# Bringing the rows of a triangular inverse to their places from inside the stage that uses them

## The chip, the cores and the metric

The kernel runs on one core of a Trainium2 chip. The metric is the device time of one execution in microseconds (us), the median of several runs. TensorE (PE) does the matrix products, VectorE (DVE), ScalarE (ACT) and GpSimd (POOL) the rest; SyncE (SP) mainly starts DMA transfers, which ACT and POOL can start too.

## The reference, cut to what matters

Two blocks of a vision network run over x of 8 x 192 x 16 x 16. The change touches the first half of the first block: a DeltaNet layer that goes through each image in chunks of 16 tokens, with 12 heads.

```python
def step(S, inp):                       # one chunk of 16 tokens, all heads
    qi, ki, vi, bi = inp
    kk = jnp.einsum('bhid,bhjd->bhij', ki, ki)
    T = eye + jnp.where(strict, bi[..., :, None] * kk, 0.0)
    rhs = bi[..., None] * (vi - jnp.einsum('bhcd,bhde->bhce', ki, S))
    U = jax.scipy.linalg.solve_triangular(T, rhs, lower=True)
    qk = jnp.einsum('bhid,bhjd->bhij', qi, ki)
    O = jnp.einsum('bhcd,bhde->bhce', qi, S) + jnp.einsum('bhij,bhje->bhie', jnp.where(incl, qk, 0.0), U)
    S_new = S + jnp.einsum('bhcd,bhce->bhde', ki, U)
    return (S_new, O)
...
x = x + _L0_conv_ref(_ln_c(x), ...)      # the layer above
t = t + _L0_ffn_ref(_ln_t(t), ...)       # mixture of experts
x = x + _L1_conv_ref(_ln_c(x), ...)      # window attention
t = t + _L1_ffn_ref(_ln_t(t), ...)       # mixture of experts
```

The kernel inverts every T (a 16 x 16 unit triangle per chunk and head) once, ahead of the scan over the chunks.

## The kernel before, in words

The 2048 tokens are 16 tiles of 128 (`I = 16`, index `i`). The program is a sequence of stages, each a block in which every engine has its own instruction stream; at the end of a block all engines meet at a barrier. The stages are `front_stage`, `chunk_stage`, `scan_stage`, the first mixture of experts, the window attention, and the second mixture of experts.

`front_stage` normalizes x, projects it and forms the dot products of the keys. These go through small transfers (`A<-row`, L228, sixteen of 102 KB) into `A`, in which a partition holds one chunk: 128 chunks on 128 partitions. VectorE turns them into `NB` (L471) and does the substitution for all chunks at once (L480, L482), which leaves the inverses in `XT`, one chunk per partition. The chunk stage wants them the other way, one token per partition, in `Tn`. So 16 transfers `Tn<-XT` follow, one for each tile of 8 chunks: 96 KB each, from 8 partitions to 128, in runs of 768 bytes. SP starts the even ones (L231) and ACT the odd ones (L400) once the semaphore `inverse` is up, and SP waits for all sixteen at the end of its stream:

```python
            sp.wait_ge(inverse, 1)
            for i in range(0, I, 2):
                sp.dma_start(Tn[:, i, :], XT[8 * i:8 * i + 8, :, :, :].rearrange("p j h i -> p j (h i)")).then_inc(tn_loaded, 16)
            sp.wait_ge(tn_loaded, 16 * I)
```

Then come the barrier at the end of the block (its instructions carry L190), the clearing of the stage's semaphores with a second barrier (`free_sems`, L91), and `chunk_stage`.

`chunk_stage` loops over the 16 tiles. POOL gives out a few starting counts (`primed`, L525). On VectorE `expand(i)` (L644) reads `Tn[:, i]` and writes `Xp`; on TensorE `apply_t(i)` (L545) multiplies with it, `outer(i)` (L558, L563) forms the transition matrices and `apply_p(i)` (L575) the local outputs. VectorE takes the results: `MT` (L659), then `expand(i + 2)`, `mask_k(i + 2)` (L649), `NN` (L668) and `R` (L674). TensorE's loop is a hardware loop over pairs of tiles. SP has nothing to do in this stage: it goes straight to the barrier at its end (L502).

`MT` lies at a fixed address, 169888 (2048 bytes per tile and partition), and `NN` right behind it. `A`, `NB` and `XT` live in the front stage's own memory and are given up at its end.

Of the kernel before, what the change touches and what calls it, by code (L numbers as in the profile page):

```python
# [20 lines left out]
P = 128  # L21
B, D, L = 8, 192, 256
T = B * L
I = T // P
# [38 lines left out]

class Core:


    def __init__(self, nc, ctx):
        self.nc, self.ctx, self.sems = nc, ctx, []
# [110 lines left out]
            ins.then_inc(self.copied, 1)  # L179


def front_stage(c, x, weights, W, Wo, wo_in, coords, coords_in, qkv, beta, PT, Tn, bm):

# [4 lines left out]
    with ExitStack() as scope:  # L190
# [7 lines left out]
        kqn = c.sb("kqn", [P, 2, 2 * D], F32, scope)  # L198
        odd = c.sb("odd", [P, 2, D], F32, scope)
        row = c.sb("row", [P, RING, ROW], F32, scope)  # L200
        A = c.sb("A", [P, CH, ROW], F32, scope)
        NB = c.sb("NB", [P, CH, NH, CH], F32, scope)
        XT = c.sb("XT", [P, CH, NH, CH], F32, scope)
        minus = c.sb("minus", [P, D], F32, scope)
        prod = c.sb("prod", [P, 56 * NH], F32, scope)
        x_loaded = [c.sem(f"x_loaded{b}") for b in range(B)]
        row_sent = [c.sem(f"row_sent{s}") for s in range(RING)]
        (eye_set, consts, x_turned, x_copied, stats_done, std_ready, xn_ready, xn_turned, xn_copied, projected, taken,
         squared, summed, rooted, scaled, kq_turned, kq_taken, kq_done, odd_done, row_ready, kq_read, x_zero, nb_ready,
         placed, inverse, tn_loaded, bm_done, masks) = (  # L210
            c.sem(f"f_{n}") for n in (
                "eye_set", "consts", "x_turned", "x_copied", "stats_done", "std_ready", "xn_ready", "xn_turned", "xn_copied",
                "projected", "taken", "squared", "summed", "rooted", "scaled", "kq_turned", "kq_taken", "kq_done", "odd_done",
                "row_ready", "kq_read", "x_zero", "nb_ready", "placed", "inverse", "tn_loaded", "bm_done", "masks"))
        xc = c.tT
        block = scope.enter_context(nc.Block())
        X_BANK, XN_BANK, PROJ, KQT, KQ = 0, 2, 4, 0, 2
# [2 lines left out]
        @block.sync  # L220
        def _(sp):
            for b in range(B):
                for hf in range(2):
                    sp.dma_start(xc[0:HALF, hf, b * L:(b + 1) * L], x[b, hf * HALF:(hf + 1) * HALF].rearrange("c h w -> c (h w)"))\
                        .then_inc(x_loaded[b], 16)
            for i in range(I):
                sp.wait_ge(row_ready, i + 1)
                sp.dma_start(A[8 * i:8 * i + 8, :, :], row[:, i % RING, :]).then_inc(row_sent[i % RING], 16)  # L228
            sp.wait_ge(inverse, 1)
            for i in range(0, I, 2):  # L230
                sp.dma_start(Tn[:, i, :], XT[8 * i:8 * i + 8, :, :, :].rearrange("p j h i -> p j (h i)")).then_inc(tn_loaded, 16)  # L231
            sp.wait_ge(tn_loaded, 16 * I)

        @block.gpsimd
        def _(g):
# [128 lines left out]
        @block.scalar  # L364
        def _(a):
            for n, w in enumerate(weights):
                a.dma_start(W[:, :, n * D:(n + 1) * D] if n < 3 else W[:, :, 3 * D:], w.rearrange("(f c) o -> c f o", f=2))\
                    .then_inc(c.w0_loaded, 16)
            a.dma_start(Wo[:, :, :], wo_in.rearrange("(f c) o -> c f o", f=2)).then_inc(c.wo_loaded, 16)
            for w in range(2):  # L370
                a.dma_start(coords[w * WL:(w + 1) * WL, :], coords_in[:, w * WL // 2:(w + 1) * WL // 2]).then_inc(c.coords_loaded, 16)
            for i in range(I):
                a.wait_ge(x_turned, i + 1)
                a.copy(c.X[:, i, :], c.ps[:, X_BANK + i % 2, 0:D]).then_inc(x_copied, 1)
            a.wait_ge(stats_done, 1)
            a.activation(rstd[:, :], rstd[:, :], ACT.Sqrt).then_inc(std_ready, 1)
            for i in range(I):
                b0 = PROJ + 2 * (i % 2)
                a.wait_ge(projected, i + 1)
                a.activation(qkv[:, i, 0:2 * D], c.ps[:, b0, 0:2 * D], ACT.Silu)  # L380
                a.activation(qkv[:, i, 2 * D:3 * D], c.ps[:, b0 + 1, 0:D], ACT.Silu)
                a.activation(beta[:, i, :], c.ps[:, b0 + 1, D:D + NH], ACT.Tanh, scale=0.5).then_inc(taken, 1)
            a.wait_ge(summed, I + 1)
            a.activation(ss[:, :, :], ss[:, :, :], ACT.Sqrt).then_inc(rooted, 1)
            for i in range(I):
                a.wait_ge(kq_turned, i + 1)
                if i >= 2:
                    a.wait_ge(kq_done, i - 1)
                k = c.ps[0:HALF, KQT + i % 2, 0:2 * P].rearrange("c (f p) -> c f p", f=2)
                q = c.ps[0:HALF, KQT + i % 2, 2 * P:4 * P].rearrange("c (f p) -> c f p", f=2)  # L390
                for e in range(2):
                    a.activation(kq[:, i % 2, e, :, :], k, ACT.Copy, scale=c.par[0:HALF, e:e + 1])
                a.copy(kq[:, i % 2, 2, :, :], q).then_inc(kq_taken, 1)
            a.wait_ge(x_zero, 1)
            a.wait_ge(nb_ready, 1)
            for j in range(CH - 1):
                a.copy(XT[:, j, :, j + 1:], NB[:, j, :, j + 1:]).then_inc(placed, 1)
            a.wait_ge(inverse, 1)
            for i in range(1, I, 2):
                a.dma_start(Tn[:, i, :], XT[8 * i:8 * i + 8, :, :, :].rearrange("p j h i -> p j (h i)")).then_inc(tn_loaded, 16)  # L400

        @block.vector
        def _(v):
# [87 lines left out]
    return g * 4 + f * 2 + e  # L491


def chunk_stage(c, qkv, PT, Tn, bm, MT, NN, RT):

# [4 lines left out]
    with ExitStack() as scope:  # L502
# [13 lines left out]
        Y0 = c.XN  # L516
        block = scope.enter_context(nc.Block())
        sl = lambda r: slice(r * 32, r * 32 + 32)

        @block.gpsimd  # L520
        def _(g):
# [117 lines left out]
        @block.vector  # L639
        def _(v):  # L640
            def expand(i):
                if i >= 2:
                    v.wait_ge(wu_done, i - 1)
                v.tensor_tensor(Xp[:, i % 2, :, :, :], Tn[:, i, :].rearrange("p (h m) -> p h m", h=NH).unsqueeze(2).to_broadcast([P, NH, 2, CH]),  # L644
                                bm[:, i, :, :].unsqueeze(3).to_broadcast([P, NH, 2, CH]), ALU.mult).then_inc(xp_ready, 1)

            def mask_k(i):
                for e in range(2):
                    ins = v.tensor_scalar(Km[:, i % KM, e, :], qkv[:, i, D:2 * D], c.par[:, e:e + 1], None, ALU.mult)  # L649
                ins.then_inc(km_ready, 1)  # L650

            v.wait_ge(primed, 1)
            expand(0)
            mask_k(0)
            expand(1)
            mask_k(1)
            for i in range(I):
                v.wait_ge(mn_done, i + 1)
                v.tensor_tensor(MT[:, i, :, :], c.ps[0:HALF, MNB:MNB + 4, 0:P],  # L659
                                c.bmask[0:HALF, :].unsqueeze(1).to_broadcast([HALF, 4, P]), ALU.mult).then_inc(m_taken, 1)  # L660
                if i + 2 < I:
                    expand(i + 2)
                    mask_k(i + 2)
                elif i + 2 == I:
                    v.tensor_copy(spare[:, 7:8], c.par[:, 0:1]).then_inc(xp_ready, 1)
                v.wait_ge(ne_done, i + 1)
                n_part = c.ps[0:HALF, MNB:MNB + 4, P:2 * P].rearrange("c r (a m) -> c r a m", a=2)
                v.scalar_tensor_tensor(NN[:, i, :, :, :].rearrange("c r x d -> c r (x d)"), n_part[:, :, 1, :], c.par[0:HALF, 1:2],  # L668
                                       nt[:, i % 2, :, :],
                                       ALU.mult, ALU.add).then_inc(mn_taken, 1)  # L670
                v.wait_ge(pw_done, i + 1)
                if i:
                    v.wait_ge(rt_done, i)
                v.tensor_tensor(R[:, i % 2, :], qkv[:, i, 0:D], c.ps[:, PWB, 0:D], ALU.subtract).then_inc(r_ready, 1)  # L674
# [917 lines left out]

W2_AT, W1_AT, B2_AT = 133024, 169888, 219040
MT_AT, NN_AT = 169888, 202656


def program(nc, x, L0_conv_Wq, L0_conv_Wk, L0_conv_Wv, L0_conv_Wb, L0_conv_Wo, L0_ffn_router_w, L0_ffn_w1, L0_ffn_b1,
            L0_ffn_w2, L0_ffn_b2, L1_conv_Wq, L1_conv_Wk, L1_conv_Wv, L1_conv_Wo_w, L1_conv_Wo_b, L1_conv_rel_pos_bias,
            L1_conv_rel_coords, L1_ffn_gate_w, L1_ffn_gate_b, L1_ffn_w1, L1_ffn_b1, L1_ffn_w2, L1_ffn_b2, out):
    with ExitStack() as ctx:  # L1600
# [29 lines left out]
        with ExitStack() as s0:  # L1630
            Wo = c.sb("Wo0", [HALF, 2, D], F32, s0)
            coords = c.sb("coords", [P, WL // 2], I32, s0)
            with ExitStack() as s1:
                RT = c.tT
                bm = c.sb("bm", [P, I, NH, 2], F32, s1)
                Tn = c.sb("Tn", [P, I, D], F32, s1)
                PT = c.sb("PT", [P, I, NH, 32], F32, s1)
                qkv = c.sb("qkv", [P, I, 3 * D], F32, s1)
                held = len(c.sems)
                with ExitStack() as s2:  # L1640
                    W = c.sb("W0", [HALF, 2, 3 * D + NH], F32, s2)
                    beta = c.sb("beta", [P, I, NH], F32, s2)
                    front_stage(c, x, (L0_conv_Wq, L0_conv_Wk, L0_conv_Wv, L0_conv_Wb), W, Wo, L0_conv_Wo, coords,
                                L1_conv_rel_coords, qkv, beta, PT, Tn, bm)
                c.free_sems(held)
                chunk_stage(c, qkv, PT, Tn, bm, MT, NN, RT)
            picks = c.sb("picks", [P, WL // 2, NH], F32, s0)
            raw = c.sb("raw", [P, WL, NH], F32, s0)
            scan_stage(c, MT, NN, RT, Wo, first, coords, L1_conv_rel_pos_bias, picks, raw, bias)
# [43 lines left out]
```

## Time and profile before

| | |
|---|---|
| median of 3 runs | 765.95 us (765.41 to 766.38) |
| the profiled execution's own time | 768.76 us |
| its span, from the first to the last instruction | 767.0 us |
| PE, DVE, ACT, POOL busy | 586.0, 316.5, 266.4, 207.5 us |
| mean granted TensorE clock | 0.777 of full speed |

Times inside the kernel are counted from the start of the span. The 1.8 us between span and time lie before the first and behind the last instruction. The profiled execution took 2.8 us longer than the median of the runs.

### The profile page before, as it was taken

The page shows a single profiled execution, that of the slowest core. Times are in us where ns is not written, and L with a number is a line of the kernel's source. Part 1 is how long each engine was busy: PE and PEld are TensorE (multiplying, and loading weights), DVE is VectorE, ACT ScalarE, POOL GpSimd, SP SyncE. Part 2 cuts the span into 40 slices and gives each one's busy share as a digit, 9 for nine tenths or more (in the row PEclk, how much of TensorE's full clock was granted, in tenths as well). Part 3 has the DMA queues.
Part 4 walks back from the last instruction along what each step waited for, and adds up shares of the span by engine and source line. Part 5 has one row for each costly group of instructions (what it writes and reads, how often), then busy time and mean ns, then how long its engine had stood idle before and what let it go on. Part 6 is the DMA issues. An engine that isn't in the chain of part 4 may idle for free. (4 is left out here: it accounts for less than half of the span.)

```text
span 767.0 us, 28796 instructions
## 1 busy us (share of the span) xinstructions
PE 586.0 (76%) x12756; PEld 522.5 (68%) x12756; DVE 316.5 (41%) x832; ACT 266.4 (35%) x606; POOL 207.5 (27%) x266
## 2 busy tenths in 40 slices
PE   4986920169987889767999828999967579999982
PEld 3764720168877767657999816888857569899972
DVE  5444777126555434441111163678754501111102
ACT  4343420014434433221222223566643034434412
POOL 5334540001117730001334300223222023344320
PEclk9995875559995555556999955799985559999997
DMA  4000110300008580300111025910002001111115
GB/s 114 2 0 14 47 31 8 75 4 0 0 0 317 148 195 3 113 1 21 32 43 42 27 88 150 337 58 2 3 1 83 1 21 37 38 40 39 37 33 164
DMA packets 32168, 45.41 MB, mean 59 GB/s; under 512 B 4723, under 2 KB 25460, under 8 KB 32100
## 3 DMA queue, kind: packets, MB, share of 16 engines
q1 hardware_dynamic: 25044, 35.19, 15.2%
q0 software_dynamic: 4768, 7.87, 3.7%
q10 hardware_dynamic: 2288, 1.40, 0.8%
q8 instruction: 48, 0.79, 0.4%
q14 instruction: 20, 0.16, 0.1%
HBM read 30.46 MB, written 10.32 MB: 53 GB/s over the span
## 5 line engine op out<-in xcount | busy, mean ns | idle before, releaser
L1095 PE MATMUL ps<-xTb,w1sb 96*128 96x128 f32 (+1 forms) x552 | 68.3, 282 | 0.0
L1095 PEld LDWEIGHTS ps<-xTb,w1sb 96*128 96x128 f32 (+1 forms) x552 | 66.4, 198 | 0.1
L545 PE MATMUL ps<-KV,Xp 32*32 32x32 f32 x1632 | 19.4, 204 | 51.8 <-DVE Xp L644 50.9
L545 PEld LDWEIGHTS ps<-KV,Xp 32*32 32x32 f32 x1632 | 17.7, 115 | 55.8 <-issue 55.8
L155 PE MATMUL ps<-ident,XN 128*96 128x128 f32 x96 | 27.5, 425 | 28.5 <-DVE XN L130 28.5
L1105 PE MATMUL ps<-W,hTb 128*128 x276 | 48.5, 326 | 0.0
L1175 DVE TENSOR_TENSOR yob<-ps,b2b 128x192 f32<-128x192 f32 x23 | 8.2, 358 | 95.8 <-PE ps L1105 95.8
L1095 PE MATMUL ps<-xTa,W 97*128 97x128 f32 (+1 forms) x384 | 47.3, 281 | 0.0
L1095 PEld LDWEIGHTS ps<-xTa,W 97*128 97x128 f32 (+1 forms) x384 | 46.0, 197 | 0.1
L1147 ACT ACTIVATE hTb<-ps 128x768 f32<-128x768 f32 x23 | 18.6, 810 | 76.3 <-PE ps L1095 76.3
L1452 POOL TENSOR_TENSOR sc<-sc,wsm 128x768 f32<-128x768 f32 x16 | 23.5, 1471 | 78.3 <-DVE wsm L1538 78.3
L1105 PEld LDWEIGHTS ps<-W,hTb 128*128 128x128 f32 x276 | 44.4, 190 | 0.0
L1065 POOL DMA_INDIRECT y_b<-yob,invb x23 | 22.7, 987 | 76.2 <-DVE yob L1175 76.2
L155 PEld LDWEIGHTS ps<-ident,XN 128*96 128x96 f32 x96 | 18.7, 232 | 31.7 <-DVE XN L130 31.1
L1361 PE MATMUL ps<-tT,WT 96*96 96x128 f32 x256 | 38.7, 315 | 0.8 <-PEq L1194 0.8
L1128 ACT COPY w1sb<-W 97x1536 f32 x23 | 33.6, 1465 | 15.3 <-DVE expert_ofb L1009 15.2
L1361 PEld LDWEIGHTS ps<-tT,WT 96*96 96x96 f32 x256 | 34.8, 192 | 2.9 <-issue 1.6
L1055 POOL DMA_INDIRECT xdb<-xn_b,sourceb x23 | 22.4, 972 | 42.3 <-DVE invb L1013 35.6
L1105 PE MATMUL ps<-W,hTa 128*128 128x192 f32 x192 | 33.7, 326 | 0.0
L726 POOL DMA_INDIRECT picks<-in_L_conv_rel_pos_bias,coords x32 | 30.7, 960 | 9.7 <-issue 9.5
L1175 DVE TENSOR_TENSOR ysa<-ps,b2b 128x192 f32<-128x192 f32 x16 | 5.7, 358 | 64.8 <-PE ps L1105 64.8
L1105 PEld LDWEIGHTS ps<-W,hTa 128*128 128x128 f32 x192 | 30.9, 190 | 0.0
(281 smaller groups left out, 1341.8 us busy)
## 6 DMA issues: line engine op xcount, KB each, us to landing
W<-in_L_ffn_w SPq DMA_DIRECT2D x32, 576.0 KB, 17.6
A<-row SPq DMA_DIRECT2D x16, 102.0 KB
tT<-in_x SPq DMA_DIRECT2D x16, 96.0 KB, 3.7
b2b<-in_L_ffn_b SPq DMA_DIRECT2D x2, 768.0 KB, 17.1
y_a<-zeros SPq DMA_DIRECT2D x1, 1536.0 KB
xn_a<-XN SPq DMA_DIRECT2D x4, 384.0 KB, 2.5
XN<-y_a SPq DMA_DIRECT2D x4, 384.0 KB, 4.6
xn_b<-XN SPq DMA_DIRECT2D x4, 384.0 KB, 3.5
```

The costliest lines, as they stand in the source:

```text
L155: ins = pe.transpose(c.ps[0:HALF, i % 4, hf * P:(hf + 1) * P], c.XN[:, i, hf * HALF:(hf + 1) * HALF], c.ident[:, :])
L545: ins = pe.matmul(out[sl(r), h], Xp[sl(r), s, slot(h), :, :].rearrange("p e m -> p (e m)"), kv[sl(r), s, :, h, :], start=True, stop=True)
L726: g.indirect_dma_start(out=picks[:, m, :], out_offset=None, in_=table, in_offset=bass.IndirectOffsetOnAxis(ap=coords[:, m:m + 1], axis=0)) ...
L1055: g.indirect_dma_start(out=self.xd[:, s, :], out_offset=None, in_=self.xn_dram, in_offset=bass.IndirectOffsetOnAxis(ap=self.source[:, t:t ...
L1065: g.indirect_dma_start(out=self.y_dram, out_offset=bass.IndirectOffsetOnAxis(ap=self.inv[:, t:t + 1], axis=0), in_=self.yo[:, t % 2, :], i ...
L1095: ins = pe.matmul(c.ps[:, self.H_BANK + 2 * s + f // 3, (f % 3) * P:(f % 3 + 1) * P], w1, self.xT[0:K, s, hf, :], start=(hf == 0), stop=(h ...
L1105: ins = pe.matmul(c.ps[:, self.Y_BANK + s, 0:D], self.hT[:, s, f, :], W2[:, bass.ds(e * FC + f, 1), :], start=(f == 0), stop=(f == FC - 1))
L1128: a.copy(self.w1s[:, s, :, :], self.W1[:, bass.ds(2 * e, 2), :]).then_inc(self.w1_ready, 1)
L1147: a.activation(self.hT[:, s, :, :].rearrange("p (a f) t -> p a (f t)", a=2), c.ps[:, self.H_BANK + 2 * s:self.H_BANK + 2 * s + 2, 0:3 * P] ...
L1175: v.tensor_tensor(dst[:, s:s + 1, :], c.ps[:, self.Y_BANK + s:self.Y_BANK + s + 1, 0:D], self.b2[:, bass.ds(e, 1), :], ALU.add).then_inc(s ...
L1361: ins = pe.matmul(c.ps[0:HALF, QK, (2 * n + of) * P:(2 * n + of + 1) * P], WT[0:HALF, n, ci, of * HALF:(of + 1) * HALF], c.tT[0:HALF, ci, ...
L1452: g.tensor_tensor(sc[:, r, :, :], sc[:, r, :, :], sm[:, r, :].unsqueeze(2).to_broadcast([P, NH, WL]), ALU.mult).then_inc(p_ready, 1)
```

## The change

The transfers `Tn<-XT` are the same sixteen, but they are started in two places. In `front_stage` SP starts the transfers of tiles 0 and 2 and ACT that of tile 1, and nobody waits for them there. In `chunk_stage` SP has a stream of its own, which starts tiles 3 to 15. One semaphore for all transfers is replaced by eight (`TN_RING = 8`), used in turn: a transfer i of 8 or more waits until transfer i - 8 has landed. They are set up ahead of the stage, so they are not cleared between the two. `expand(i)` on VectorE waits for its own transfer.

As the source must now live on, `XT` gets a fixed address, 181568, inside the region of `MT`: it covers the tail of MT's tile 5 and tiles 6 to 11 (`OVER_XT = 5`). So ahead of its write of `MT[:, 5]` VectorE waits for all eight semaphores, that is, for all sixteen transfers. `A` moves to the bytes behind `XT`, over the end of `MT` and the start of `NN`.

```diff
+def send_tn(q, c, XT, Tn, i):
+    s = i % c.TN_RING
+    if i >= c.TN_RING:
+        q.wait_ge(c.tn_loaded[s], 16 * (i // c.TN_RING))
+    q.dma_start(Tn[:, i, :], XT[8 * i:8 * i + 8, :, :, :].rearrange("p j h i -> p j (h i)")).then_inc(c.tn_loaded[s], 16)
...
-        A = c.sb("A", [P, CH, ROW], F32, scope)
-        XT = c.sb("XT", [P, CH, NH, CH], F32, scope)
+        A = c.sb_at("A", [P, CH, ROW], XT_AT + 4 * CH * NH * CH)
...
             sp.wait_ge(inverse, 1)
-            for i in range(0, I, 2):
-                sp.dma_start(Tn[:, i, :], XT[8 * i:8 * i + 8, :, :, :].rearrange("p j h i -> p j (h i)")).then_inc(tn_loaded, 16)
-            sp.wait_ge(tn_loaded, 16 * I)
+            send_tn(sp, c, XT, Tn, 0)
+            send_tn(sp, c, XT, Tn, 2)
...
             a.wait_ge(inverse, 1)
-            for i in range(1, I, 2):
-                a.dma_start(Tn[:, i, :], XT[8 * i:8 * i + 8, :, :, :].rearrange("p j h i -> p j (h i)")).then_inc(tn_loaded, 16)
+            send_tn(a, c, XT, Tn, 1)
...
+        @block.sync                      # in chunk_stage
+        def _(sp):
+            for i in range(3, I):
+                send_tn(sp, c, XT, Tn, i)
...
             def expand(i):
+                v.wait_ge(c.tn_loaded[i % c.TN_RING], 16 * (i // c.TN_RING + 1))
...
             for i in range(I):
+                if i == OVER_XT:
+                    for q in range(c.TN_RING):
+                        v.wait_ge(c.tn_loaded[q], 16 * (I // c.TN_RING))
                 v.wait_ge(mn_done, i + 1)
...
 MT_AT, NN_AT = 169888, 202656
+XT_AT = 181568
+OVER_XT = (XT_AT - MT_AT) // (4 * 4 * P)
...
+                XT = c.sb_at("XT", [P, CH, NH, CH], XT_AT)
+                c.tn_loaded = [c.sem(f"tn_loaded{q}") for q in range(c.TN_RING)]
```

## Rows read from the trace of the kernel before

**Rows 1.** Busy time by stretch: start, end, length, each engine, clock, DMA share, GB/s
```profile
130.40:148.00 17.60, 0.00 (x0) 0.00 (x0) 0.00 (x0) 0.20 (x1) 0.21 (x2) 0.50 0.38 89
```

**Rows 2.** Order of time: start, duration, instruction, in brackets idle time and releaser
```profile
130.40 12.79 ACTq L400 DMA_DIRECT2D Tn<-XT  x8
...
148.29 0.82 DVE L644 TENSOR_TENSOR Xp<-Tn,bm 128x384 f32<-128x384 f32 x1 [17.91 <-POOL spare L525]
```

**Rows 3.** Barrier at the front stage's end, line L190: durations in ns, starts
```profile
L190 ACTq DRAIN  x1: 498/498/498, 143.2 to 143.2; - x1
L190 SPq COMPARE_BRANCH  x1: 33/33/33, 146.7 to 146.7; - x1
L190 DVEq EVENT_SEMAPHORE  x1: 21/21/21, 147.0 to 147.0; - x1
```

**Rows 4.** SP's waits from 80 to 160 us: total, times, longest
```profile
SPq L190 <- DMA Tn<-XT: 5.1, 1, 5.1
```

**Rows 5.** Starting of transfers: single ones in time, then ns min/median/max by line
```profile
130.40 0.69 SPq L231 DMA_DIRECT2D Tn<-XT  x1
130.40 1.53 ACTq L400 DMA_DIRECT2D Tn<-XT  x1
L231 SPq DMA_DIRECT2D Tn<-XT x8: 632/1444/2003, 130.4 to 139.8; - x8
```

**Rows 6.** Busy time in single microseconds while the transfers run (columns of rows 1)
```profile
131.00:132.00 1.00, 0.00 (x0) 0.00 (x0) 0.00 (x0) 0.00 (x0) 0.00 (x0) 0.50 0.11 15
132.00:133.00 1.00, 0.00 (x0) 0.00 (x0) 0.00 (x0) 0.00 (x0) 0.00 (x0) 0.50 0.45 49
133.00:134.00 1.00, 0.00 (x0) 0.00 (x0) 0.00 (x0) 0.00 (x0) 0.00 (x0) 0.50 0.41 58
134.00:135.00 1.00, 0.00 (x0) 0.00 (x0) 0.00 (x0) 0.00 (x0) 0.00 (x0) 0.50 0.51 115
```

**Rows 7.** The transfers before, A<-row: starting on SP, and the instruction behind the last
```profile
L228 SPq DMA_DIRECT2D A<-row x16: 597/615/834, 68.3 to 102.7; - x16
...
106.51 0.33 DVE L469 TENSOR_SCALAR minus<-A 128x192 f32<-128x192 f32 x1 [3.82 <-DMA A<-row]
```

**Rows 8.** VectorE in the chunk stage, in order of time
```profile
158.38 0.55 DVE L644 TENSOR_TENSOR Xp<-Tn,bm 128x384 f32<-128x384 f32 x1
...
166.63 0.69 DVE L659 TENSOR_TENSOR MT<-ps,bmask 96x512 f32<-96x512 f32 x1 [5.19 <-PE ps L563]
...
173.50 0.69 DVE L659 TENSOR_TENSOR MT<-ps,bmask 96x512 f32<-96x512 f32 x1 [3.53 <-PE ps L563]
...
185.92 0.69 DVE L659 TENSOR_TENSOR MT<-ps,bmask 96x512 f32<-96x512 f32 x1 [1.63 <-PE ps L563]
...
195.98 0.47 DVE L668 SCALAR_TENSOR_TENSOR NN<-ps,par,n_even 96x256 f32<-96x256 f32 x1
196.38 0.33 DVE L674 TENSOR_TENSOR R<-qkv,ps 128x192 f32<-128x192 f32 x1
198.34 0.69 DVE L659 TENSOR_TENSOR MT<-ps,bmask 96x512 f32<-96x512 f32 x1 [1.63 <-PE ps L563]
```

**Rows 9.** TensorE's waits for nothing shown ("issue") in the chunk stage's first tiles
```profile
156.68 0.31 PE L558 MATMUL ps<-Km,WU 32*32 32x64 f32 x2 [1.85 <-issue]
...
168.05 1.51 PE L575 MATMUL ps<-WU,PTr 32*32 32x32 f32 x96 [1.49 <-issue]
```

**Rows 10.** DMA queues: Tn (130 to 148), then instructions in 148 to 172 and 268 to 283
```profile
q10 hardware_dynamic: 1088, 0.79, 19.5%
q8 instruction: 6, 0.10, 1.5%
q8 instruction: 3, 0.05, 1.6%
```

**Rows 11.** The granted clock where it rises, front stage and chunk stage (columns of rows 1)
```profile
83.50:84.00 0.50, 0.50 (x21) 0.17 (x29) 0.50 (x3) 0.01 (x1) 0.00 (x0) 0.70 0.43 95
172.50:173.00 0.50, 0.50 (x70) 0.50 (x62) 0.00 (x0) 0.00 (x0) 0.00 (x0) 0.96 0.00 0
```

More of the change, by code:

```diff
@@ L64 @@
 class Core:
+    TN_RING = 8
     def __init__(self, nc, ctx):
@@ L179, in scalar, with front_stage @@
             ins.then_inc(self.copied, 1)
-def front_stage(c, x, weights, W, Wo, wo_in, coords, coords_in, qkv, beta, PT, Tn, bm):
+def send_tn(q, c, XT, Tn, i):
[3 more added lines that the diff above has]
+    q.dma_start(Tn[:, i, :], XT[8 * i:8 * i + 8, :, :, :].rearrange("p j h i -> p j (h i)")).then_inc(c.tn_loaded[s], 16)
+def front_stage(c, x, weights, W, Wo, wo_in, coords, coords_in, qkv, beta, PT, Tn, XT, bm):
     nc = c.nc
@@ L200, in front_stage @@
         row = c.sb("row", [P, RING, ROW], F32, scope)
-        A = c.sb("A", [P, CH, ROW], F32, scope)
-        NB = c.sb("NB", [P, CH, NH, CH], F32, scope)
-        XT = c.sb("XT", [P, CH, NH, CH], F32, scope)
         minus = c.sb("minus", [P, D], F32, scope)
         prod = c.sb("prod", [P, 56 * NH], F32, scope)
+        NB = c.sb("NB", [P, CH, NH, CH], F32, scope)
+        A = c.sb_at("A", [P, CH, ROW], XT_AT + 4 * CH * NH * CH)
         x_loaded = [c.sem(f"x_loaded{b}") for b in range(B)]
@@ L209, in front_stage @@
          squared, summed, rooted, scaled, kq_turned, kq_taken, kq_done, odd_done, row_ready, kq_read, x_zero, nb_ready,
-         placed, inverse, tn_loaded, bm_done, masks) = (
+         placed, inverse, bm_done, masks) = (
             c.sem(f"f_{n}") for n in (
@@ L213, in front_stage @@
                 "projected", "taken", "squared", "summed", "rooted", "scaled", "kq_turned", "kq_taken", "kq_done", "odd_done",
-                "row_ready", "kq_read", "x_zero", "nb_ready", "placed", "inverse", "tn_loaded", "bm_done", "masks"))
+                "row_ready", "kq_read", "x_zero", "nb_ready", "placed", "inverse", "bm_done", "masks"))
         xc = c.tT
@@ L491, in slot, with chunk_stage @@
     return g * 4 + f * 2 + e
-def chunk_stage(c, qkv, PT, Tn, bm, MT, NN, RT):
+def chunk_stage(c, qkv, PT, Tn, XT, bm, MT, NN, RT):
     nc = c.nc
@@ L1643, in program @@
                     front_stage(c, x, (L0_conv_Wq, L0_conv_Wk, L0_conv_Wv, L0_conv_Wb), W, Wo, L0_conv_Wo, coords,
-                                L1_conv_rel_coords, qkv, beta, PT, Tn, bm)
+                                L1_conv_rel_coords, qkv, beta, PT, Tn, XT, bm)
                 c.free_sems(held)
-                chunk_stage(c, qkv, PT, Tn, bm, MT, NN, RT)
+                chunk_stage(c, qkv, PT, Tn, XT, bm, MT, NN, RT)
             picks = c.sb("picks", [P, WL // 2, NH], F32, s0)
```

## The prediction, made before the change was run

> **What bounds the kernel now.** I read the busy time by stretch first. Between 130.4 and 148.0 us nothing computes: PE and DVE stand at zero, ACT and POOL at 0.2 us, and only the transfers move, 1.57 MB at a DMA share of 0.38 [rows 1]. So this stretch is no engine's bound; it is one wait of the whole core. The view in order of time says for what: the inverse is done at 130.4, SP and ACT start eight transfers each, ACT over 12.79 us, and VectorE comes back with `expand(0)` at 148.29 after 17.91 us [rows 2]. The releaser named there, a POOL count, only marks the stage's start; the cause is one step earlier. SP's own waits name it: 5.1 us for `Tn<-XT` at the barrier line [rows 4], ended at 146.7 [rows 3].
>
> Behind it the chunk stage is a chain of its own: 4.14 us a tile at the full clock (185.92 to 198.34 is three tiles), with VectorE waiting 1.63 us for PE in each [rows 8]. It does not need sixteen tiles of `Tn` at its start. It needs tiles 0 and 1, then tile 2 at 158.38, 10.1 us in [rows 8]. Every later stage starts at its own barrier and issues its own loads there, so an earlier end of the chunk stage should pass through whole.
>
> **The change, part by part.**
>
> *Front: three transfers instead of sixteen.* SP starts tiles 0 and 2 (0.69 us for the first, 0.63 the shortest), ACT tile 1 (1.53 us) [rows 5]. ACT is last: 130.40 + 1.53 = 131.93, and its drain of 0.50 us [rows 3] makes 132.43. That drain does not wait for data: it began at 143.2 and was over at 143.7, while SP was still waiting for transfers until 146.7 [rows 3]. From SP's wake at 146.7 the barrier was through at 147.0 [rows 3] and `expand(0)` started at 148.29, so 0.3 us for the barrier and 1.29 for the second barrier, the starting counts and the first instruction. The new stage can start `expand(0)` at 132.43 + 0.3 + 1.29 = 134.0.
>
> *The new wait of expand(0).* Tile 0 must have landed. Its bounds: the bytes moved in the same microseconds of before add up to 15, 64, 122 and 237 KB at 132, 133, 134 and 135 us [rows 6]. If tile 0 had the engines to itself, its 98.3 KB would be across by 133.6; if it shares evenly with tile 1, 197 KB, by 134.65. The nearest single transfer, the last `A<-row`, was started at 102.7 and its reader ran at 106.51 [rows 7]: 3.8 us, which here gives 134.2. I take 134.5, between the last two, and 134.0 to 135.0 as bounds. So the new wait costs about 0.5 us beyond the barrier, with SP and ACT having nothing behind it. `expand(1)` comes over a microsecond later and finds tile 1 landed. **Term: 148.29 - 134.5 = 13.8 us earlier (13.3 to 14.3).**
>
> *Thirteen transfers moved into the chunk stage.* SP had no work there, so its starting time costs nobody. Alone on its queue SP needed 0.62 us a transfer for `A<-row` (0.83 at most) [rows 7]; beside ACT it needed 1.44 and at most 2.00 [rows 5]. At 1.44 us tile 3 lands some 5 us after the start and tile 15 some 22 us after, 13 x 1.44 + 3. Tile 3 is wanted a full iteration behind tile 2, at about 19 us. The wait for all sixteen ahead of `MT[:, 5]` (in time the sixth MT, 185.92 before) comes 37.6 us after the start [rows 8]. Both find their transfers landed. Cost 0. The cover ends when a transfer takes over (37.6 - 3) / 13 = 2.66 us. The ring of eight never holds SP: tile 11 is the first to reuse a transfer of this stage, eight starts earlier.
>
> *Waits added on VectorE.* Sixteen in `expand`, eight ahead of `MT[:, 5]`. A satisfied semaphore event of VectorE took 21 ns [rows 3], so the upper end is 24 x 0.021 = 0.5 us. The lower is 0: `R` already stands behind two waits, and it starts at 196.38 while `NN` (195.98 + 0.47) is still running [rows 8], and the eight fall into the 1.63 us that VectorE idles. I take 0.
>
> *Other work beside the transfers.* In its first loop pass PE stops for 1.5 to 1.9 us at a time, five times, of which one and the last are shown [rows 9], with the instruction queue moving one packet of 16 KB each time: its code arrives. Before, no other transfer ran then. Now the thirteen do, for some 11 us, in which about three of the six packets fall. A packet took 1.5% of 16 x 24 us / 6 = 0.96 us in the quiet, and 1.6% of 16 x 15 us / 3 = 1.28 us under weight loads that fill the engines [rows 10]. The Tn transfers fill only about half (share 0.51 in [rows 6]). Bounds 0 to 3 x 0.32 = 1.0 us; I take 0.4.
>
> The Trainium skill speaks against this part: "DMA: Bandwidth & Descriptors", section "Queues, rings and completion order", says that each DMA engine goes round its queues and changes only at packet ends, 9 to 17 descriptors. An estimate by it: a descriptor of the Tn transfers took 19.5% of 16 x 18 us / 1088 = 52 ns [rows 10], 17 of them 0.88 us, three times 2.6 us, which would make the sum 11.2 instead of 13.4.
>
> *The clock.* It is granted at half (1.2 GHz) in the idle stretch [rows 1] and rises to full (2.4 GHz) at about 172.5 [rows 11], 24 us after the stage's start, as it did at about 83.7 in the front stage's matmuls [rows 11]. The start of the work moves and the rise should move with it. A tile at half clock took 173.50 - 166.63 - 1.49 = 5.4 us [rows 8, 9] against 4.14, so each microsecond of delay costs 0.23. Two microseconds either way is 0.5 us; I take 0.
>
> **Sum:** -13.8 + 0 + 0 + 0.4 + 0 = -13.4 us. The profiled execution's 768.76 us would become 755.4; it lies 2.8 us above the median of the runs, 765.95, which becomes **752.5 us**.
>
> **The rivals.**
>
> *Code arrival is held up.* If the engines are shared evenly, each of the three packets takes twice its 0.96 us and all of it lands on PE, which is waiting: 2.9 us. Gain 13.8 - 2.9 = 10.9, time 755.0. For it: PE is bound by this arrival in just that stretch [rows 9]. Against: 1.28 us under much heavier traffic. The Trainium skill's rule on the engines' queues ("DMA: Bandwidth & Descriptors", "Queues, rings and completion order") is this case.
>
> *The barrier waits for the three landings after all.* 295 KB are across at about 135.5 (237 at 135, then 115 per us [rows 6]); with the 1.6 us from SP's wake to `expand(0)` the stage starts at 137.1. Gain 11.2 - 0.4 = 10.8, time 755.1. Against: ACT's drain of 0.50 us.
>
> *The single queue is too slow.* Place: VectorE ahead of `MT[:, 5]`. Each transfer beyond 2.66 us adds 13 times the excess, and the gain of 13.4 is gone at 3.7 us. If transfers went one behind another at 5 us, 13 x 5 = 65 - 37.6 = 27 us lost: 765.95 - 13.4 + 27 = 780, slower. For it: a single landing took 3.8 us. Against: starts follow each other at 0.6 to 2.0 us with data flowing at 115 GB/s.
>
> *The time is given back later,* by a stage that waits for something not tied to its start: 765.95 at most, no change. I find no such load; the stages' transfers start behind their barriers.
>
> **How the numbers follow.** Likeliest 0.76, with 751.4 to 753.6 of its own (13.3 to 14.3 for the start, 0 to 1.0 for code, 0.5 for waits and the clock). Code 0.11, barrier 0.05, slow queue 0.03, given back 0.03, a somewhat larger gain 0.02. The range 751.0 to 755.6 takes in the bounds and the two rivals at 755. A change of under 0.2% (1.5 us) cannot be told from none in this kernel; so faster 0.94, the same 0.03 (given back), slower 0.03 (slow queue).
>
> **What would show it.** `expand(0)` at about 134.5, released by a DMA or by the starting count; SP starting thirteen transfers at 0.6 to 1.4 us each right behind the barrier; no DMA wait at `MT[:, 5]`; 4.14 us a tile as before; PE's stops still 1.5 to 2 us; span shorter by 13 to 14 us. Wrong would be: stops of 3 us, `expand(0)` near 137, a DMA wait in the loop, or a clock that rises much later than 24 us behind the stage's start.

## The result, and the profile after

| | before | changed |
|---|---|---|
| median | 766.16 us (4 runs, 765.41 to 766.8) | 755.11 us (4 runs, 752.85 to 756.46) |
| ratio | | 0.9833, 95% interval 0.980 to 0.9866 |
| profiled execution, its span | 767.0 us | 751.1 us |

The kernel became 12.8 us faster by the ratio (10.3 to 15.3), 11.1 by the medians; 752.5 us had been forecast, with a range of 751.0 to 755.6. The profiled execution of the changed kernel is the fastest of its four, and that of the kernel before, 768.76 us, is slower than all four of the runs in the table, so the two spans flatter the change; where that comes from is shown below. The ratios below leave out executions in a slower state of the chip and the medians keep them: one of 23 of the kernel before, without which its 769.07 us would be 768.76, and one of 12 in run 2.

The changed kernel in order of time around the stage's start (start, duration, instruction, in brackets idle time and releaser), to be set against [rows 2]:

```profile
128.33 0.45 DVE L488 TENSOR_TENSOR XT<-XT,prod 128x168 f32<-128x168 f32 x1
128.81 17.37 SPq L188 DMA_DIRECT2D Tn<-XT  x15
128.81 1.52 ACTq L188 DMA_DIRECT2D Tn<-XT  x1
131.63 0.26 POOL L533 MEMSET R<- 128x192 f32 x1 [27.95 <-POOLq L92]
...
131.99 0.10 POOL L536 MEMSET spare<- 128x1 f32 x1
...
132.77 0.61 DVE L656 TENSOR_TENSOR Xp<-Tn,bm 128x384 f32<-128x384 f32 x1 [3.99 <-DMA Tn<-XT]
...
134.37 0.56 DVE L656 TENSOR_TENSOR Xp<-Tn,bm 128x384 f32<-128x384 f32 x1 [0.52 <-DMA Tn<-XT]
```

The empty stretch of 17.91 us [rows 2] is now 3.99. It ends with a transfer and not with the barrier: POOL's starting counts are there at about 132.1, tile 0 at 132.77. So the barrier has moved out of the way, and what ends last is the landing of one transfer, 0.7 us behind the counts.

The barrier of the changed kernel (durations in ns, starts), against [rows 3]:

```profile
L199 SPq DRAIN  x1: 470/470/470, 130.2 to 130.2; - x1
L199 ACTq DRAIN  x1: 331/331/331, 130.4 to 130.4; - x1
L199 DVEq EVENT_SEMAPHORE  x1: 21/21/21, 130.9 to 130.9; - x1
```

It was through at 130.9, 1.9 us ahead of the first landing: it does not wait for data in flight. The transfers themselves (ns min/median/max of starting one, first and last start), against [rows 5]:

```profile
L188 SPq DMA_DIRECT2D Tn<-XT x15: 605/1003/1476, 128.8 to 144.7; - x15
L188 ACTq DMA_DIRECT2D Tn<-XT x1: 1523/1523/1523, 128.8 to 128.8; - x1
```

The last of the sixteen was started at 144.7, 12 us into the stage. VectorE's write of `MT[:, 5]`, which has to have them all, comes at 170.10:

```profile
165.86 0.69 DVE L674 TENSOR_TENSOR MT<-ps,bmask 96x512 f32<-96x512 f32 x1 [1.63 <-PE ps L574]
...
170.10 0.69 DVE L674 TENSOR_TENSOR MT<-ps,bmask 96x512 f32<-96x512 f32 x1 [1.73 <-PE ps L574]
...
L673 DVEq EVENT_SEMAPHORE  x1: 50/50/50, 170.0 to 170.0; - x1
```

Its idle time is 1.73 us, released by PE, against 1.63 in the tile before: the eight waits show as 0.10 us (runs 2 and 3, which have the same waits, show 1.73 too). The tile took 4.24 us instead of 4.14, and the next nine 4.13 to 4.21.

TensorE's stops for code in the first loop pass, against [rows 9], and the queues from 132 to 156 us, against [rows 10]:

```profile
137.09 0.55 PE L556 MATMUL ps<-KV,Xp 32*32 32x32 f32 x25 [0.74 <-issue]
...
141.30 0.31 PE L569 MATMUL ps<-Km,WU 32*32 32x64 f32 x2 [2.11 <-issue]
...
144.97 0.42 PE L586 MATMUL ps<-WU,PTr 32*32 32x32 f32 x11 [1.55 <-issue]
...
148.79 0.33 PE L574 MATMUL ps<-WU,Km 32*32 32x32 f32 x8 [1.00 <-issue]
...
152.37 1.50 PE L586 MATMUL ps<-WU,PTr 32*32 32x32 f32 x96 [1.47 <-issue]
```

```profile
q1 hardware_dynamic: 1925, 1.39, 27.4%
q8 instruction: 6, 0.10, 1.6%
```

The five stops sum to 6.87 us; before they were 0.74, 1.85, 1.86, 1.01 and 1.49, 6.95 us. Six packets of code took 1.6% of 16 x 24 us, 1.02 us each, against 0.96, a difference of one in the last digit of the row. In this execution the thirteen transfers beside them made the stops no longer.

**Where the 15.9 us of the two profiled spans are:**

| stretch | before | changed | difference |
|---|---|---|---|
| span's start to the end of the inverse | 130.37 | 128.78 | 1.59 |
| to `expand(0)` | 17.92 | 3.99 | 13.93 |
| to the scan stage's first VectorE instruction | 82.48 | 82.26 | 0.22 |
| to the end | 536.2 | 536.1 | 0.1 |

The scan stage's first VectorE instruction starts at 230.77 us before and at 215.03 in the changed kernel. The second line is the change. The first lies ahead of the first transfer. What differs there is the granted clock of 63 to 101 us, in which the front stage's dot products run (start, end, length, PE, PEld, DVE, ACT, POOL, clock, DMA share, GB/s). The kernel before:

```profile
63.00:101.00 38.00, 33.42 (x1599) 25.86 (x1597) 25.34 (x75) 17.43 (x48) 24.22 (x39) 0.73 0.15 39
```

The changed kernel:

```profile
63.00:101.00 38.00, 30.80 (x1599) 24.09 (x1597) 26.75 (x80) 17.44 (x48) 25.92 (x42) 0.85 0.16 42
```

The same 1599 matmuls took 30.80 us busy at a mean clock of 0.85 and 33.42 at 0.73. In the changed kernel's execution the clock stood at 2.4 GHz from 67.5 to 74.5 us already, fell to 1.2 and rose again at 81; in the one before it rose once, at 83.7 [rows 11]. Whether that is the cause of the 1.59 us, and whether it belongs to the change, is asked below.

### The profile page after: what moved, and what is told of

It is laid out like the page before. It is cut to its first block and busy times, and to the rows that moved or that the text cites. A ratio compares the mean times of both kernels' runs of the same rounds, so it can differ in the third digit from the quotient of the medians.

```text
span 751.1 us, 28814 instructions
## 1 busy us (share of the span) xinstructions
PE 583.6 (78%) x12756; PEld 520.1 (69%) x12756; DVE 316.4 (42%) x832; ACT 266.3 (35%) x606; POOL 207.4 (28%) x266
## 5 line engine op out<-in xcount | busy, mean ns | idle before, releaser
L1162 ACT ACTIVATE hTb<-ps 128x768 f32<-128x768 f32 x23 | 18.6, 810 | 74.5 <-PE ps L1110 74.5
```

The lines of the kernel that those rows point to most:

```text
L1162: a.activation(self.hT[:, s, :, :].rearrange("p (a f) t -> p a (f t)", a=2), c.ps[:, self.H_BANK + 2 * s:self.H_BANK + 2 * s + 2, 0:3 * P] ...
```

## The experiments

All compare with the kernel before, run on the same chip.

**1. The changed kernel again.** No edit; more executions of both kernels.

> The changed kernel as it is, for a closer interval. Theory (the chunk stage starts 13.9 us sooner behind the inverse and everything behind it keeps its length): 13.4 us faster than before, 12.5 to 14.3, and in the trace about 4 us from the end of the inverse to the first expand against 17.9. Rival (part is given back in undisturbed executions, to code arrival or the new waits): 10 to 11.5 us faster. Second rival (part of the profiled 15.9 us came from a longer stretch of full clock in the front stage, by chance): the time from the span's start to the end of the inverse differs again by 1 to 2 us in this trace, one way or the other.

Measured: 755.33 us against 769.07 (ratio 0.9849, 0.9816 to 0.9882), which is 11.6 us by the ratio, 9.1 to 14.2 by its interval, and 13.7 us between the medians. From the inverse to `expand(0)` 4.00 us. The front stage took 128.63 us to the end of the inverse, with one rise of the clock, at 80.4 us, and no early one. So the two executions of this kernel agree at 128.6 to 128.8 us on different clock histories; what this says of the 1.6 us is taken up behind run 7. From the end of the inverse to the end of the span, where the front stage drops out, it took 623.7 us, the first one 622.3, the kernel before 636.6: 13.0 and 14.3 us. The times do not part the theory from the rival of 10 to 11.5: it lies inside their interval and next to the 11.6. These two spans do.

The two executions of the changed kernel differ by 1.3 us behind the inverse, most of it in the chunk stage: from `expand(0)` to the scan stage's first VectorE instruction it took 83.37 us here, 82.26 in the first trace and 82.48 in the kernel before. Here the clock rose at 158.9 us, 26.3 us behind `expand(0)`; in the first trace it rose at 156.2, 23.4 behind it (columns as above, run 1 and the first trace):

```profile
158.50:159.00 0.50, 0.50 (x57) 0.50 (x51) 0.45 (x1) 0.00 (x0) 0.00 (x0) 0.56 0.00 0
```

```profile
156.00:156.50 0.50, 0.50 (x55) 0.50 (x50) 0.00 (x0) 0.00 (x0) 0.00 (x0) 0.82 0.00 0
```

This comes back in the part on the clock, with all the traces.

**2. New addresses and waits alone.**

```diff
             sp.wait_ge(inverse, 1)
-            send_tn(sp, c, XT, Tn, 0)
-            send_tn(sp, c, XT, Tn, 2)
+            for i in range(0, I, 2):
+                send_tn(sp, c, XT, Tn, i)
+            for s in range(c.TN_RING):
+                sp.wait_ge(c.tn_loaded[s], 32)
...
-            send_tn(a, c, XT, Tn, 1)
+            for i in range(1, I, 2):
+                send_tn(a, c, XT, Tn, i)
...
-        @block.sync
-        def _(sp):
-            for i in range(3, I):
-                send_tn(sp, c, XT, Tn, i)
```

> The new addresses, the eight semaphores and all of VectorE's new waits, but all sixteen transfers start from SP and ACT in the front stage and SP waits for them there, as before. Theory: within 0.5 us of the kernel before (plus 0 to 0.5 us for 24 waits that are satisfied; about 0.1 of it at the write of MT of tile 5). Rival (the waits or the new addresses cost or give something): over 1 us from the kernel before.

Measured: 768.97 us against 769.07, ratio 0.9995 (0.9968 to 1.0022). The inverse ended at 130.15 and the first `expand` started 17.4 us later, 0.5 us less than before:

```profile
147.52 0.82 DVE L655 TENSOR_TENSOR Xp<-Tn,bm 128x384 f32<-128x384 f32 x1 [17.36 <-POOL spare L535]
```

Everything of the change but the moved transfers shows no effect; by the interval it is worth at most 2.5 us one way and 1.7 the other.

**3. All sixteen started in front, not waited for there.** As run 2, without SP's two lines of waiting.

> All sixteen transfers start in the front stage from SP and ACT as before, but nobody waits for them there; expand waits for its own. It parts starting the transfers from waiting for them. Theory (what held the stage is the starting, 12.8 us on ACT, more than the landing): barrier at 130.4 + 12.8 + 0.5, first expand some 15 us behind the inverse, so 3 us faster than before, and 10 us slower than the changed kernel. Rival (the wait for landing was what cost): 10 us or more faster than before.

Measured: 766.0 us against 769.07, ratio 0.9978 (0.9951 to 1.0005): 3.1 us by the medians, 1.7 by the ratio, none to 3.8 by the interval. The trace shows more than these times can:

```profile
143.83 0.82 DVE L653 TENSOR_TENSOR Xp<-Tn,bm 128x384 f32<-128x384 f32 x1 [14.46 <-POOL spare L533]
...
L188 ACTq DMA_DIRECT2D Tn<-XT x8: 1144/1480/2037, 129.4 to 140.4; - x8
...
L199 ACTq DRAIN  x1: 497/497/497, 141.9 to 141.9; - x1
```

ACT was still starting transfers until 141.9. Of the 13.9 us that the change takes out of the stretch, 3.45 (17.91 - 14.46) are the waiting for data and the other 10.5 (14.46 - 3.99) the starting of thirteen transfers ahead of a barrier. Against run 2, from which this run differs by SP's waiting alone, the waiting is 2.9 us (17.36 - 14.46). The theory holds. A reader of [rows 4] alone, where SP's wait of 5.1 us stands, would have removed the wait and kept the larger part.

**4. The transfers out of the way of the code.**

```diff
-            for i in range(3, I):
+            for i in range(3, 5):
+                send_tn(sp, c, XT, Tn, i)
+            sp.wait_ge(mn_done, 2)
+            for i in range(5, I):
                 send_tn(sp, c, XT, Tn, i)
```

> The changed kernel, but in the chunk stage SP starts only tiles 3 and 4 at once and the other eleven after TensorE's second tile, when TensorE's loop has been read in: no transfer runs beside most of the code's arrival. Theory: as the changed kernel within 0.5 us, TensorE's five stops for code 0.7 to 2.1 us each, 6.9 us in sum, as in both kernels. Rival (code arrival shares the DMA engines with the transfers): 1 to 3 us faster than the changed kernel, with shorter stops.

Measured: 757.31 us, ratio 0.988 (0.9844 to 0.9916). Not faster than the changed kernel (755.33 us, ratio 0.9849 on the same chip); its median is 2.0 us higher, more than the 0.5 that was expected, but the intervals overlap, and from `expand(0)` to the scan stage both traces have 83.37 us. TensorE's stops, two of five, beside almost empty queues:

```profile
140.67 0.31 PE L572 MATMUL ps<-Km,WU 32*32 32x64 f32 x2 [1.84 <-issue]
...
152.00 1.50 PE L589 MATMUL ps<-WU,PTr 32*32 32x32 f32 x96 [1.48 <-issue]
```

All five are 0.74, 1.84, 1.58, 1.28 and 1.48 us, 6.92 in sum, against 6.87 in the first trace of the changed kernel, with the transfers beside them. One pair would prove little, as the sum scatters: with the transfers beside them the five stops sum to 6.87, 7.33 (run 1), 6.37 and 6.34 (runs 7 and 8, below), without them to 6.95 (before), 7.18 and 6.98 (runs 2 and 3) and 6.92. No lengthening shows in these eight traces, and so the rival of 1 to 3 us is out.

**5. One transfer at a time.** Only tile 0 starts in front, SP starts tiles 1 to 15 in the chunk stage.

```diff
-    TN_RING = 8
+    TN_RING = 1
```

> The changed kernel with a ring of one: only tile 0 starts in the front stage, and in the chunk stage SP starts each transfer when the one before has landed, some 3.5 us apart (landing takes 3.3 to 4 us from the start in the traces). XT lies where the change puts it. Theory (the transfers are free as long as all have landed 37.6 us into the stage): the last lands about 15 x 3.5 = 52 us in, so VectorE waits some 15 us ahead of the write of MT of tile 5 and nowhere else in the loop, except some 2 us at tile 1; the gain of 13.4 is used up: from 3 us faster to 4 us slower than before. Rival (tiles arriving late would cost tile by tile, in each expand): waits of a DMA spread over the expands and few at MT.

Measured: 773.69 us against 767.94, ratio 1.0083 (1.0058 to 1.0108): 6.4 us slower (4.5 to 8.3), more than was expected. VectorE around the sixth MT, and SP's starts:

```profile
166.78 0.69 DVE L671 TENSOR_TENSOR MT<-ps,bmask 96x512 f32<-96x512 f32 x1 [1.63 <-PE ps L571]
188.53 0.69 DVE L671 TENSOR_TENSOR MT<-ps,bmask 96x512 f32<-96x512 f32 x1 [19.18 <-DMA Tn<-XT]
```

```profile
L188 SPq DMA_DIRECT2D Tn<-XT x16: 604/604/693, 129.8 to 184.9; - x16
```

The pace was (184.9 - 129.8) / 15 = 3.67 us, so the last one landed at 188.5, 55 us into the stage, and VectorE lost 19.18 - 1.63 = 17.6 us in one place. The stage lost more than that: the clock, at 2.4 GHz from 157.8, fell to 1.2 at 175 in that wait, and the tile behind took 193.72 - 188.53 = 5.2 us instead of 4.14. No other `expand` but the second waited for a transfer. The theory has the place and the mechanism; its end point was some 2 us too low, as the pace was 3.67 us where 3.5 had been taken and the fall of the clock was not foreseen.

**6. The same slow transfers, the source elsewhere.**

```diff
-XT_AT = 181568
+XT_AT = 190368
```

> As the one before, but XT lies 8800 bytes higher, so that only MT of tile 10 and later tiles overlap it: VectorE waits for all transfers ahead of MT of tile 10, some 58 us into the stage. Theory: with the same slow transfers hardly any wait is left but about 2 us at tile 1; 10 to 13 us faster than before, so the place of XT and not the pace of the transfers is what costs in the run before. Rival (the pace costs by itself): as slow as the run before.

Measured: 756.23 us against 767.94, ratio 0.9859 (0.9822 to 0.9896), by the ratios as fast as the changed kernel. The wait for all transfers has moved to MT of tile 10, 59.6 us behind `expand(0)`, and costs nothing there:

```profile
136.38 0.56 DVE L653 TENSOR_TENSOR Xp<-Tn,bm 128x384 f32<-128x384 f32 x1 [2.67 <-DMA Tn<-XT]
...
192.31 0.69 DVE L671 TENSOR_TENSOR MT<-ps,bmask 96x512 f32<-96x512 f32 x1 [1.70 <-PE ps L571]
```

The pace was (185.0 - 128.8) / 15 = 3.75 us here. So it costs little by itself: the second `expand` waits 2.67 us, and from the end of the inverse to the end of the span it took 624.9 us, where the changed kernel took 622.3 and 623.7. The place where it costs much is the write over the source, and its due time is set by an address.

**7 and 8. Fewer transfers in front.** Run 7 has SP start tiles 0 and 1 and ACT none; run 8 has SP start tile 0 alone.

```diff
             send_tn(sp, c, XT, Tn, 0)
-            send_tn(sp, c, XT, Tn, 2)
+            send_tn(sp, c, XT, Tn, 1)
...
-            a.wait_ge(inverse, 1)
-            send_tn(a, c, XT, Tn, 1)
...
-            for i in range(3, I):
+            for i in range(2, I):
```

Run 8 drops the line of tile 1 as well, and its loop is `range(1, I)`.

> SP starts tiles 0 and 1 in the front stage, one behind the other, ACT none; the other fourteen in the chunk stage. Theory (the stage's start hangs on the landing of tile 0, 4.0 us behind the end of the inverse, and 0.6 us of that is sharing with tiles 1 and 2): the first expand 3.4 to 3.9 us behind the inverse, time within 0.7 us of the changed kernel. Rival (the barrier is what ends last): no move at all.

> Only tile 0 is started in the front stage, by SP; the other fifteen in the chunk stage. Theory: tile 0 lands at the earliest, 3.3 to 3.6 us behind the inverse, and the first expand starts then; tile 1, started behind the barrier, some 3.5 us later holds the second expand by 1 to 2 us, most of which TensorE's first stop for code hides; time within 1 us of the changed kernel. Rival (TensorE needs tile 1 at once): 2 us slower than the changed kernel.

Measured: single times of 759.58 and 754.46 us. The first `expand` of run 7 and of run 8:

```profile
138.76 0.72 DVE L654 TENSOR_TENSOR Xp<-Tn,bm 128x384 f32<-128x384 f32 x1 [3.87 <-DMA Tn<-XT]
```

```profile
131.05 0.10 POOL L533 MEMSET spare<- 128x1 f32 x1
...
132.41 0.56 DVE L653 TENSOR_TENSOR Xp<-Tn,bm 128x384 f32<-128x384 f32 x1 [3.88 <-DMA Tn<-XT]
...
134.42 0.56 DVE L653 TENSOR_TENSOR Xp<-Tn,bm 128x384 f32<-128x384 f32 x1 [0.99 <-DMA Tn<-XT]
```

Run 7's first `expand` is within the 3.4 to 3.9 us that were expected, run 8's is not: tile 0 alone lands 3.88 us behind the inverse, not 3.3 to 3.6, although run 8's starting counts are there 1.3 us ahead of it. The premise of both theories missed by size: alone tile 0 took 3.87 to 3.93 us (runs 5, 6 and 8), with tiles 1 and 2 beside it 3.96 to 4.00 (the changed kernel, runs 1 and 4), so sharing costs some 0.1 us, not 0.6. The 3.9 us are the transfer itself. As far as single executions tell, the choice of three in front is as good as one or two: from `expand(0)` to the scan stage runs 7 and 8 took 82.22 and 82.29 us, the changed kernel 82.26 and 83.37.

Run 7's time, 4.3 us above run 1's median where at most 0.7 was expected, has another cause, which bears on the 1.6 us left open at run 1. From the end of the inverse to the end of the span it took 622.9 us, like the changed kernel. But its inverse ended at 134.89 us, 6.1 later than the changed kernel's, on code that is the same until then but for what SP and ACT do behind the inverse:

```profile
63.00:101.00 38.00, 33.09 (x1319) 25.00 (x1327) 20.77 (x64) 15.24 (x42) 20.95 (x32) 0.59 0.13 35
```

Mean clock 0.59, and 1319 matmuls done where others had 1599. The clock was high from 67.5 to 74, as in the changed kernel's first trace, but after the fall it rose only at 101.4. Run 3, whose sixteen transfers start in front, has the early spell of full clock too, and ended its inverse at 129.37; run 2 has not, and ended at 130.15. So of the ten executions the three with sixteen transfers in front ended the inverse at 129.4 to 130.4 us, six of the others at 128.4 to 129.8 and one at 134.9. Without run 7 the means are 130.0 and 128.8 us, 1.2 us apart, about as much as each group scatters (1.0 and 1.4 us). So the first line of the table may be chance; whether a microsecond of it belongs to the change, whose code before that point differs only in addresses and lengths, stays open. None of the sums here needs it.

## Why the prediction was right, and where a step missed

**The stage's start.** Forecast 13.8 us earlier behind the inverse (13.3 to 14.3); measured 13.93. Its parts: the barrier was to let `expand(0)` go 3.6 us behind the inverse (134.0 - 130.4), and the starting counts came 3.3 us behind it; tile 0 was to land 4.1 us behind it and landed 3.99. The row that priced it best was the nearest single transfer, `A<-row` at 3.8 us [rows 7]; the reckoning by shared bytes suggested a share of about 1 us for the neighbours, where some 0.1 was measured (runs 5, 6 and 8).

**The second expand** was said to find tile 1 landed; it waited 0.52 us. This step missed. ACT's transfer, started at the same moment as SP's first, landed 1.6 us later. The first MT came 9.63 us behind `expand(0)` instead of 9.48, the second 18.19 instead of 18.34, so what it cost was made up a tile later.

**Thirteen transfers for nothing.** Held: none of the later `expand` waits, none at MT of tile 5 beyond the 0.10 us of eight satisfied waits. The threshold was said to be 2.66 us a transfer; in the changed kernel SP started thirteen in the stage from 131.6 to 144.7 us, 1.09 us apart, which stays below, and run 5's 3.67 is above: there the last landing, 54.9 us into the stage, less the due time, 37.3 us in the changed kernel's trace, is the 17.6 us that were lost.

**The waits** were taken as 0, with 0.5 as the upper end. Run 2: 0.1 us between the medians, inside an interval of some 2 us either way; the trace has 0.10 us at the eight waits.

**The code** was taken as 0.4 us, which is less than the stops scatter: 6.34 to 7.33 us in four traces with the transfers beside them, 6.92 to 7.18 in four without (run 4). So the term is not confirmed, and nothing larger is there. The rule of the Trainium skill that spoke against the change ("DMA: Bandwidth & Descriptors", "Queues, rings and completion order": an engine changes queues only at packet ends) gave 2.6 us, and TensorE's stops did not grow. Here the measurement decides. Why the rule cost nothing no run shows; what the traces have is that the transfers leave over half of the DMA engines' time free (share 0.44 from 132.8 to 142.4 us), and that in the first trace the stops end 3.6 to 4.2 us apart, where a packet takes about 1 us.

**The clock** was taken to move with the stage, at a cost of 0, with 0.5 us for a rise two microseconds off. In the first trace it did: it rose 23.4 us behind `expand(0)`, against 24.2 before. In run 1, the same kernel, it rose 26.3 us behind it. Over the traces there are two groups: a rise at 23.4 to 24.3 us and a stretch of 82.22 to 82.62 us from `expand(0)` to the scan stage (before, the changed kernel's first trace, runs 2, 7 and 8), and a rise at 26.1 to 26.5 us and 83.15 to 83.74 us (runs 1, 3, 4 and 6). So a late rise goes with about 1 us more, twice what was allowed for it. It is not tied to the transfers in the stage, as run 3 starts none there; whether they make it more frequent, ten traces cannot say. So this term was taken too small for such executions.

**The sum** of -13.4 stands against 12.8 by the ratio and 11.1 by the medians in the result, 11.6 and 13.7 in run 1, and 13.0 and 14.3 by the spans from the end of the inverse. What these cannot say is whether it is 11 or 14: the front stage, ahead of the first transfer, scatters by more than a microsecond with the clock's history, and the chunk stage by one. The median of 755.11 us lies in the range but not in the 751.4 to 753.6 of the likeliest case, nor in the 754.2 that its bounds reach when added up; it is closest to the rivals at 755.0 and 755.1, which the traces exclude. So the time is inside the range partly by luck, because the range had been widened for two things that did not happen; what was right is the mechanism, and the traces show it, not the median.

**The rivals.** Code held up: out by the stops of run 4 and of the seven traces set beside it there. The barrier waiting for landings: out by the barrier at 130.9. The slow queue: its mechanism is real and slower than before, shown by run 5; the unaltered queue is nowhere near. (Its price at 5 us a transfer left out the 3 us of the last landing that its own threshold counts: 30 us lost, not 27.) Given back later: the scan stage to the end took 536.2 us before and 536.1 and 536.3 in the changed kernel's two traces.

## What to carry to other kernels

When a stage waits for many transfers and uses them one by one, find out when it needs each: here three of sixteen in front were enough, and starting the other thirteen ahead of the barrier cost 10.5 us against 2.9 to 3.5 for waiting for their data. Removing a wait moves less than moving the work in front of it. A source that must live on in memory which is about to be overwritten gets its due time from its address: the same slow transfers cost 17.6 us of waiting ahead of that write at one offset and none 8800 bytes higher.

## What the runs showed of the hardware

- A transfer of 96 KB between partitions took 3.87 to 4.00 us from the end of the inverse to its reader, alone or with one or two others in flight; one at a time they followed each other at 3.67 and 3.75 us, several at a time at 1.09 us.
- Starting such a transfer took SP 0.60 us when nothing else was in flight (run 5, all sixteen between 604 and 693 ns), 1.00 us in the median and up to 1.48 with others ahead of it (the changed kernel), and 1.44 in the median beside ACT [rows 5]. The barrier behind the front stage did not wait for such transfers to land: it was through 1.9 us ahead of the first landing.
- The front stage took from 128.4 to 134.9 us in ten executions. The granted clock rose once, at 80 to 86 us, in six of them, at 67.5 and again at 81 in three, and at 67.5 and again only at 101.4 in the longest one. Two kernels whose profiled spans differ by 16 us need not differ by 16.
